# All four softmax heads scaled by ScalarE, two transposed heads copied by VectorE, and smaller transposes in a new row order

### What does this kernel compute?

```
# x is (256 rows, 256 tokens, 128 channels); 4 heads of 64; 8 experts, the best 2 are taken
def attention_part(u, mask, ...):                 # u = layernorm without weights of x
    x = layernorm(u, gamma, beta)                 # over the channels
    q, k, v = x @ Wq / 8, x @ Wk, x @ Wv          # for each row: 256 tokens x (4 heads x 64)
    dpa = einsum('nsqhc,nsvhc->nsqvh', k, q) + 1e9 * (mask - 1) + x @ Wb
    attention = softmax(dpa, over the 256 v)
    out = einsum('nsqvh,nsvhc->nsqhc', attention, v) * sigmoid(x @ Wu + bu)
    return (out @ Wo + bo) * mask
x = x + attention_part(layernorm(x), ...)
t = layernorm(x)
probs = softmax(t @ router_w + router_b); top_p, top_i = top_k(probs, 2); top_p /= sum(top_p)
x = x + sum over the two picked experts of top_p * (t @ expert_w[e] + expert_b[e])
```

### What does the change do?

It gives the scaling of all four heads to ScalarE and the copies of heads 1 and 3's transposed probabilities to VectorE. The tokens and the routing weights are transposed in pieces of 64 partitions, each half into a bank of its own, with a separate wait instruction ahead; their readers join the halves again. The two pairs of transposed heads get two banks each of their own instead of sharing two. Nearly all bank places and the orders of steps on TensorE, ScalarE, VectorE and GpSimd are new. In the diff below, the bank waits (`turn`) and the steps taken out of the old orders are cut; the old orders stand in the kernel above.

```diff
--- before.py
+++ after.py
@@ -73,20 +73,20 @@
         psum = ctx.enter_context(nc.psum_tensor("bank", [P, 8, 512], F32))
         B = [psum[:, k] for k in range(8)]
-        SC_BANK = (B[2], B[7], B[1], B[6])
-        PT_BANKS = (psum[:, 3:5], psum[:, 3:5])
+        SC_BANK = (B[1], B[0], B[7], B[6])
+        PT_BANKS = (psum[:, 2:4], psum[:, 4:6])
         Q_BANK = B[5]
-        K_BANK = B[6]
-        U_BANK = B[0]
-        V_BANK = B[0]
-        AT_BANK = B[0]
-        WO_BANK = B[1]
-        TT_BANK = B[4]
-        WT_BANK = B[7]
+        K_BANK = B[0]
+        U_BANK = B[7]
+        V_BANK = B[7]
+        AT_BANK = B[2]
+        WO_BANK = B[6]
+        TT_BANKS = psum[:, 3:5]
+        WT_BANKS = psum[:, 5:7]
         WB_BANK = B[3]
-        EC_BANK = (B[2], B[7])
-        EA_BANK = (B[5], B[6])
-        EB_BANK = (B[5], B[3])
+        EC_BANK = (B[1], B[4])
+        EA_BANK = (B[2], B[7])
+        EB_BANK = (B[2], B[6])
         ident = sb("ident", [P, P])
@@ -288,6 +288,14 @@
             till(eng, s, n)
             eng.nop(nofuse=True)
+        def halves(ap):
+            return ap.rearrange("p (t k j) -> p k t j", k=2, j=HALF)
+        def halves_of(pair):
+            return pair[:, :, 0:T * HALF].rearrange("p k (t j) -> p k t j", j=HALF)
         def one(ap, r):
             return ap[r] if isinstance(r, int) else ap[bass.ds(r, 1)].squeeze(0)
@@ -314,10 +322,10 @@
             par = (off - lag) % 2
             return (xg[:, (off - lag) % 4, row, t], ln1[:, par, row, 0, t:t + 1], ln1[:, par, row, 1, t:t + 1])
-        FIRST_LOGITS = 0
+        FIRST_LOGITS = 1
         FIRST_EXPERTS = 4
         FIRST_OUTPUT = 3
-        PE_LAG, ACT_LAG, DVE_LAG, POOL_LAG, SP_LAG = 5, 4, 5, 6, 7
+        PE_LAG, ACT_LAG, DVE_LAG, POOL_LAG, SP_LAG = 5, 5, 5, 6, 7
         def drive2(eng, step, lag, peeled=0):
@@ -580,9 +588,12 @@
                     mm.then_inc(wo_ready, 1)
                 def tokens_transposed(k):
-                    till(pe, tn_s, n[k])
+                    till_alone(pe, tn_s, n[k])
                     for t in range(T):
-                        mm = transpose(TT_BANK[:, t * P:(t + 1) * P], tn[:, (off - k) % 2, t])
+                        for half in range(2):
+                            part = slice(half * HALF, (half + 1) * HALF)
+                            mm = nc.tensor.transpose(TT_BANKS[:, half, t * HALF:(t + 1) * HALF],
+                                                     tn[part, (off - k) % 2, t], ident[part, part])
                     mm.then_inc(tt_ready, 1)
                 def experts(bank, t, first, width, ready, k):
@@ -594,8 +605,11 @@
                 def weights_transposed(k):
                     till(pe, w3hi_s, n[k])
-                    till(pe, w3lo_s, n[k])
-                    transpose(WT_BANK[:, 0:P], w3[:]).then_inc(wT_ready, 1)
+                    till_alone(pe, w3lo_s, n[k])
+                    for half in range(2):
+                        part = slice(half * HALF, (half + 1) * HALF)
+                        mm = nc.tensor.transpose(WT_BANKS[:, half, 0:HALF], w3[part], ident[part, part])
+                    mm.then_inc(wT_ready, 1)
                 def weighted_biases(k):
                     till(pe, wT_s, n[k])
@@ -608,75 +622,76 @@
                 if i == FIRST_EXPERTS:
                     pe.wait_ge(lo_made, 5)
                     pe.wait_ge(eb_lo, 1)
+                if on[5]:
...
+                    experts(EB_BANK[1], 1, EXC, EXC * D, eb_ready[1], 5)
...
+                    experts(EA_BANK[0], 0, 0, EXC * D, ea_ready[0], 5)
+                if on[2]:
...
+                    project_gates(2)
                 if on[3]:
...
+                    probs_transposed(3, 3)
+                    probs_transposed(1, 3)
...
+                    probs_transposed(2, 3)
                     probs_transposed(0, 3)
+                if on[1]:
...
+                    scores(0, 1)
...
+                    scores(1, 1)
+                if on[4]:
...
+                    tokens_transposed(4)
+                if on[3]:
...
+                    attend(0, 3)
+                    attend(1, 3)
                 if on[5]:
...
                     weights_transposed(5)
                 if on[4]:
...
+                    experts(EC_BANK[1], 1, 2 * EXC, 2 * D + E, ec_ready[1], 4)
...
                     experts(EC_BANK[0], 0, 2 * EXC, 2 * D + E, ec_ready[0], 4)
...
+                if on[3]:
...
+                    bias_row(3)
                 if on[5]:
...
                     weighted_biases(5)
...
+                    experts(EA_BANK[1], 1, 0, EXC * D, ea_ready[1], 5)
                 if on[0]:
...
                     project_queries(0)
...
                 if on[3]:
                     output(3)
...
+                if on[4]:
...
+                    experts(EB_BANK[0], 0, EXC, EXC * D, eb_ready[0], 4)
+                if on[1]:
...
+                    project_values(1)
+                if on[0]:
...
+                    project_keys(0)
             drive2(pe, step2, PE_LAG)
@@ -764,7 +779,7 @@
                         till(act, ec_ready[t], n[k] - 2)
                         till(act, ea_ready[t], n[k] - 2)
                         till(act, eb_ready[t], n[k] - 2)
-                    nc.scalar.copy(tt[0][:, (off - k) % 2], TT_BANK[:, 0:L]).then_inc(tthi_s, 1)
+                    nc.scalar.copy(halves(tt[0][:, (off - k) % 2]), halves_of(TT_BANKS)).then_inc(tthi_s, 1)
                 def router_gate(k):
@@ -775,45 +790,47 @@
                 def weights_out(k):
                     till(act, wT_ready, n[k])
                     till(act, wb_ready, n[k] - 2)
-                    nc.scalar.copy(wT[:, (off - k) % 2], WT_BANK[:, 0:P]).then_inc(wT_s, 1)
+                    nc.scalar.copy(wT[:, (off - k) % 2].rearrange("p (k j) -> p k j", k=2), WT_BANKS[:, :, 0:HALF])\
+                        .then_inc(wT_s, 1)
+                if on[1]:
+                    keys_high(1)
+                if on[2]:
+                    exps(3, 1, 2)
+                    gates(2)
+                if on[3]:
+                    probs_out(0, 3)
+                    probs_out(2, 3)
+                if on[2]:
+                    exps(2, 1, 2)
+                    exps(2, 0, 2)
+                if on[4]:
+                    tokens_high(4)
+                if on[1]:
+                    exps(0, 0, 1)
+                if on[2]:
+                    exps(1, 0, 2)
+                if on[1]:
+                    exps(3, 0, 1)
+                if on[5]:
+                    weights_out(5)
+                if on[2]:
+                    norm_probs(2, 2)
+                if on[1]:
+                    exps(1, 1, 1)
+                if on[2]:
+                    norm_probs(0, 2)
+                if on[4]:
+                    router_gate(4)
                 if on[2]:
                     norm_probs(3, 2)
...
+                    norm_probs(1, 2)
+                if on[1]:
+                    values(1)
                 if on[0]:
                     queries_high(0)
...
+                if on[1]:
+                    exps(0, 1, 1)
             drive2(act, step2, ACT_LAG)
@@ -968,12 +985,14 @@
                     till(dve, prob_s[h], n[k] - 2)
                     V.reciprocal(rsum[:, (off - k) % 2, h], sums[:, (off - k) % 2, h]).then_inc(rsum_s[h], 1)
-                def norm_probs(h, k):
-                    till(dve, rsum_s[h], n[k])
-                    for a in range(T):
-                        last = V.tensor_scalar(prob[:, (off - k) % 2, h, a], prob[:, (off - k) % 2, h, a],
-                                               rsum[:, (off - k) % 2, h, a:a + 1], None, ALU.mult)
-                    last.then_inc(prob_s[h], 1)
+                def probs_out(h, k):
+                    till(dve, pt_ready[h], n[k])
+                    till(dve, pt_ready[(h + 2) % H], n[k])
+                    till(dve, pv_ready[h // 2], n[k] - 2)
+                    cols = slice(h // 2 * L, (h // 2 + 1) * L)
+                    V.tensor_copy(pT[:, (off - k) % 2, h].rearrange("p (x k j) -> p k x j", k=2, j=HALF),
+                                  PT_BANKS[h % 2][:, :, cols].rearrange("p k (x j) -> p k x j", j=HALF))\
+                        .then_inc(pT_s[h], 1)
                 def gate(k):
@@ -1011,7 +1030,8 @@
                 def tokens_low(k):
                     till(dve, tthi_s, n[k])
-                    V.tensor_tensor(tt[1][:, (off - k) % 2], TT_BANK[:, 0:L], tt[0][:, (off - k) % 2].bitcast(F32), ALU.subtract)\
+                    V.tensor_tensor(halves(tt[1][:, (off - k) % 2]), halves_of(TT_BANKS),
+                                    halves(tt[0][:, (off - k) % 2]).bitcast(F32), ALU.subtract)\
                         .then_inc(ttlo_s, 1)
                 def router_logits(k):
@@ -1064,57 +1084,59 @@
                     split_biases()
                 if i == FIRST_LOGITS:
                     bias_table()
+                if on[1]:
+                    keys_low(1)
+                if on[5]:
```

(212 more changed lines are left out.)

### Where does the old version spend its time?

How to read it: one execution, slowest core, us unless ns; L and a number is a source line. 1 busy time by engine, 2 the same in 40 slices (tenths; PEclk the granted TensorE clock), 3 DMA queues, 4 the chain that set the end, 5 groups by cost and what they waited for, 6 DMA issues and landing times. The chain is left out here.

```text
span 3447.8 us, 127198 instructions
## 1 busy us (share of the span) xinstructions
PE 3320.6 (96%) x33284; PEld 2874.2 (83%) x33284; DVE 3199.9 (93%) x13508; ACT 3053.6 (89%) x9089; POOL 2702.9 (78%) x5348
## 2 busy tenths in 40 slices
PE   6778999999999999999999999999999999999996
PEld 2337888888888888888888888888888888888885
DVE  8877999999999999999999999999999999999996
ACT  7878999999999999999999999999999999999994
POOL 7754888888888888888888888888888888888886
PEclk9999999999999999999999999999999999999998
DMA  9970111110111110111001111011110011101110
GB/s 294 303 241 22 33 32 32 32 32 32 32 32 32 32 32 32 32 32 32 32 32 32 32 32 32 32 32 32 32 32 32 32 32 32 32 32 32 32 33 15
DMA packets 166945, 171.95 MB, mean 50 GB/s; under 512 B 16708, under 2 KB 149752, under 8 KB 166776
## 3 DMA queue, kind: packets, MB, share of 16 engines
q1 hardware_dynamic: 166904, 171.48, 15.7%
HBM read 103.26 MB, written 68.16 MB: 50 GB/s over the span
## 5 line engine op out<-in xcount | busy, mean ns | idle before, releaser
L740 ACT ACTIVATE prob<-prob,neg_max 128x256 f32<-128x256 f32 x2048 | 1061.4, 522 | 15.0 <-DVE neg_max L961 14.8
L961 DVE CUSTOM_DVE_ANT_0 prob<-bank,neg_bias 128x256 f32<-128x256 f32 x2048 | 745.0, 420 | 63.7 <-PE bank L534 63.5
L1048 DVE TENSOR_TENSOR Y<-bank,wt 128x384 f32<-128x384 f32 (+1 forms) x1536 | 730.0, 503 | 9.8 <-issue 4.4
L1216 POOL TENSOR_TENSOR Y<-Y 128x512 f32<-128x512 f32 x512 | 661.5, 1292 | 59.7 <-issue 48.1
L748 ACT ACTIVATE prob<-prob,rsum 128x256 f32<-128x256 f32 x1536 | 674.3, 512 | 0.0
L757 ACT COPY pT<-bank 128x512 f32<-128x512 f32 x1024 | 550.7, 595 | 77.8 <-PE bank L549 75.9
L478 PE MATMUL bank<-we_hi,tt_hi 128*128 128x384 f32 (+1 forms) x1536 | 569.9, 371 | 0.1
L563 PE MATMUL bank<-pT,v_s 128*64 128x256 f32 x4096 | 500.9, 387 | 3.2 <-ACT pT L757 3.2
L478 PE MATMUL bank<-we_lo,tt_hi 128*128 128x384 f32 (+1 forms) x1536 | 494.4, 322 | 0.0
L478 PE MATMUL bank<-we_hi,tt_lo 128*128 128x384 f32 (+1 forms) x1536 | 492.2, 320 | 0.0
L740 ACT ACTIVATION_READ_ACCUMULATOR prob<-prob,neg_max 128x1 f32 x2048 | 421.8, 206 | 1.0 <-issue 1.0
(11 more groups left out here) (127 smaller groups left out, 9796.0 us busy)
## 6 DMA issues: line engine op xcount, KB each, us to landing
xg<-in_x_dram SPq DMA_DIRECT2D x32, 1024.0 KB, 8.3
xres<-in_x_dram SPq DMA_DIRECT2D x256, 128.0 KB, 2.1
inputs_t<-xt SPq DMA_DIRECT2D x128, 256.0 KB, 6.3
xt_f<-inputs_t SPq DMA_DIRECT2D x256, 128.0 KB, 2.1
out_dram<-outb SPq DMA_DIRECT2D x256, 128.0 KB, 1.9
pair_bias<-pb SPq DMA_DIRECT2D x128, 8.0 KB
neg_bias<-pair_bias SPq DMA_DIRECT2D x1, 896.0 KB, 5.7
stage_e<-in_L_ffn_expert_w_dram SPq DMA_DIRECT2D x1, 512.0 KB, 7.1
```

What stands on the lines that cost most here:

```text
L740: nc.scalar.activation(prob[:, (off - k) % 2, h, a], prob[:, (off - k) % 2, h, a], ACT.Exp, scale=-1.0, bias=neg_max[:, (off - k) % 2, h, ...
L961: V.tensor_tensor_reduce(prob[:, (off - k) % 2, h, a], SC_BANK[h][:, a * L:(a + 1) * L], neg_bias[:, h, a], 1.0, 0.0, ALU.add, ALU.min, ne ...
L1048: V.tensor_tensor(Y[:, (off - k) % 2, t, first * D:(first + num) * D] .rearrange("p (e c) -> p e c", e=num), bank[:, 0:num * D].rearrange( ...
L1216: Q.tensor_tensor(Y[:, (off - k) % 2, t, 0:4 * D], Y[:, (off - k) % 2, t, 0:4 * D], Y[:, (off - k) % 2, t, 4 * D:8 * D], ALU.add).then_inc ...
```

### What were the times without the change?

| What | Before |
|---|---|
| time, median of 3 (lowest to highest) | 3450.66 us (3448.91 to 3451.07) |
| time of the profiled execution | 3449.63 us |
| span of the profile | 3447.8 us |
| TensorE matmuls busy | 3320.6 us, 96% |
| TensorE weight loads busy | 2874.2 us, 83% |
| VectorE busy | 3199.9 us, 93% |
| ScalarE busy | 3053.6 us, 89% |
| GpSimd busy | 2702.9 us, 78% |
| mean granted TensorE clock | 0.993 of 2.4 GHz |

### Did it help?

New time over old: 0.9673, so faster.

| What | Before | After |
|---|---|---|
| time, median (lowest to highest) | 3449.78 us (3448.37 to 3451.07) | 3337.47 us (3335.37 to 3337.76) |
| ratio, 95% interval | | 0.9673 [0.9656, 0.969] |
| span of the profile | 3447.8 us | 3333.5 us |

The kernel is 112 us faster.

A forecast was written before the change was run, and what follows sets the result against it. TensorE was taken to bound the second stage at 12.30 us a row; 0.13 + 0.14 = 0.27 us saved over 256 rows makes 69 us, less 5 kept back, giving 3387 us, range 3362 to 3440.

The forecast's parts named there:

- the whole 0.21 us hole: TensorE, second stage: changing from full to 64-partition matmuls, 0.33 us between starts where 0.12 is usual, loses 0.21 us.
- TensorE sets the pace, VectorE and ScalarE follow: Second stage: TensorE bounds the 12.30 us row; the other engines must follow at 12.03, with 0.8 us or more slack.
- 11.2 and 11.0 were predicted: Busy us a row after moving scalings and copies: VectorE 0.5 less, to 11.2; ScalarE 0.17 less, to 11.0.
- the 0.595 assumed from ScalarE: Time in us for each of VectorE's two new copies, taken from ScalarE's copies.
- circle of waits longer than a row: Rival: waits through VectorE's eight logits, gate and routing exceed 12.30 us by 0.1 a row, 3476 us; slower overall 0.14.
- One change of shape fewer, 0.14 us a row: TensorE's row: five changes between full and 64-partition matmuls become four, saving 0.14 us a row.
- the less costly side: Pricing the one removed change of shape on TensorE at 0.14 us, where the hole showed 0.21 lost.
- Six small pieces for three full transposes, 0.13 us a row saved: TensorE: three full transposes cost 0.33 us, six 64-partition pieces at 0.033 each cost 0.20, saving 0.13 us a row.
- 5 us held back: Allowance of 5 us off the 69 us gain, for new waits at single places and a longer drain.
- a longer drain: At the kernel's end: a longer drain, sharing the 5 us kept back with new waits at single places.

### Why was the prediction right in its direction and too small?

**The main cause.** TensorE sets the pace in both kernels, and its row fell from 12.30 to 11.88 us because the new order transposes all four heads in one run of 64-partition matmuls. Before, two heads stood between full matmuls, where their 16 pieces took 0.84 us instead of 0.51 in the run: 0.33 us a row, 84 us in all. Two experiments show the price. A full matmul set between the heads of the kernel after gave 3441.2 us and the same matmul set among full ones 3353.1 us: 0.34 us a row for one more exit and entry. The Trainium skill, page "TensorEngine Tiling (Array Packing)", section "Key Properties", says that changing the tiling mode drains TensorE; the trace agrees that a change costs, with 0.09 us on entering the 64-partition work and 0.23 us on leaving it (0.12 behind the last piece and 0.11 more in the first full matmul).

**The second cause, not foreseen.** 0.12 us a row, about 30 us in all, was a wait. All four heads shared two PSUM banks, so TensorE had to let ScalarE copy heads 0 and 2 out before it could transpose 1 and 3. ScalarE was done at 1500.69 us, but the wait for it and two more wait instructions, 0.106 us apart, then stood ahead of TensorE's next weight load at 1501.02. With an added 0.12 us matmul ahead of the values' projection, six matmuls before this hole, the kernel before took 3455.8 us, 6 us more, not 30, and the hole shrank by 0.11 us: it took most of the matmul in. The new places give each pair of heads banks of its own. The prediction took the whole 0.21 us hole for a change of shape, and had no term for this wait.

**TensorE sets the pace, VectorE and ScalarE follow: right.** With VectorE's scaling cut to 8 of 256 columns, the kernel before took 3450.6 us, the same as before. After the change VectorE is busy 11.25 us and ScalarE 11.11 us a row, where 11.2 and 11.0 were predicted; VectorE's copy takes 0.682 us, more than the 0.595 assumed from ScalarE. No circle of waits longer than a row arose.

**One change of shape fewer, 0.14 us a row: the term that was mis-sized.** The prediction counted five changes of shape in a row before and four after, and priced the one that is fewer by the hole ahead of heads 1 and 3, at "the less costly side". The count is a balance: two changes, the entry and the exit of heads 2 and 0, went away, and one came, since the halved routing weights now stand between attention products and full matmuls. The exit stood in the timeline of the kernel before: the 16 pieces took 1511.79 - 1511.15 = 0.64 us instead of 0.51, and the first full matmul behind them 1512.07 - 1511.79 = 0.28 instead of 0.175. The visit that went away was worth 0.33 us, and the change that came is in the next term.

**Six small pieces for three full transposes, 0.13 us a row saved: wrong.** The spacing of 0.033 us is that of pieces inside a long run and leaves out the edges. The transposes with the holes around them took 0.55 us before and 0.58 after. For the routing weights the halves even lose: with them whole again the kernel took 3298.8 us, about 40 us less than the changed kernel. The tokens stand at the end of the 64-partition run, and there halves save: with the tokens whole, at the same place, it took 3382.0 us, about 45 more.

**The sum.** Predicted were 0.13 + 0.14 = 0.27 us a row and 5 us held back, 3387 us, range 3362 to 3440. Measured were 0.33 + 0.12 - 0.03 = 0.42 us a row, 107 us, and the profile's span is 7 us shorter still at the end, where a longer drain had been expected: 3337.5 us. The two errors in the terms partly offset each other, one too large by 0.16, the other too small by 0.31 (0.33 + 0.12 against 0.14). That the forecast came as near as 50 us is in part luck.

**What stays open.** The assignment of copies and scalings was not undone in the new order. It may be needed for that order, since copies on two engines may empty the banks sooner, but no run shows it. The separate banks were not tried without the new order either, so the 0.12 us is known as the wait that they and the order together took away.

### What carries over to other kernels?

Where TensorE sets the pace, cost a group of small-shape matmuls as entry + pieces + exit, each read as the distance between two starts, and look for an order that puts all of them in one run. Splitting a full transpose into halves gained 0.18 us a row at the end of such a run and lost 0.15 between attention products and full matmuls; one place of each kind was measured. To learn whether a hole is a wait or a change of shape, put a matmul of known cost ahead of it: a wait swallows it, a change of shape does not. Look at the hole itself as well as at the time, since a small wait elsewhere can swallow a part: among full matmuls of the changed kernel the same matmul cost 12 to 16 us, not 30.

### What did the runs show of the hardware?

- Thirty-two 64-partition transposes in one run take 1.02 us, 0.032 us each. The same 32 with one full matmul in the middle take 1.48 us, of which the matmul is worth 0.12.
- Two half transposes of the routing weights and the first experts' matmul behind them take 0.44 us; one full transpose and the same matmul take 0.29 us.
- Wait instructions on TensorE's queue that come after a late one are not free: behind the wait that ended at 1500.73 us two more followed 0.106 us apart, and the next weight load started at 1501.02.
- The best kernel measured is one of the experiments: the change with whole routing weights, 3298.8 us, 0.955 of before.
